# Two of eight experts computed for all tokens in the grouped mixtures, six gathered

## The diff under test

Experts 0 and 1 are no longer gathered. Their two layers are computed for all 2048 tokens, in eight pieces (expert, chunk of 512 tokens), from the turned and split activations of the router. VectorE multiplies each result by a gate that is zero for tokens that weren't sent to the expert or are over its 640, and adds it to x. The pieces stand in one common list of steps for all engines: some ahead of and between the table steps, one in each of the first four rounds of the loop. Six experts are gathered and scattered as before; their gathers start by halves. The tables of sums are cleared at the start of the block, x takes up half of the attention's output ahead of the routing, and the split of the router's input is made there too.

```diff
+DE = 2
...
+        keep = carve(P)
+        dgate = carve(NT * DE).rearrange("p (t e) -> p t e", t=NT)
...
+        hid_at = big_at[0]
+        dhid = [carve(HB * T).rearrange("p (h t) -> p h t", h=HB)]
         assert big_at[0] <= 12288
-        big_at[0] = 12288
-        back = [carve(NT * C).rearrange("p (t c) -> p t c", t=NT) for _ in range(2)]
-        xs_high = xTh[:].rearrange("p b t -> p (b t)")[:, 0:CAP]
-        xs_low = xTl[:].rearrange("p b t -> p (b t)")[:, 0:CAP]
+        back = [big[:, 2048 * u:2048 * u + 2048].rearrange("p (t c) -> p t c", t=NT) for u in range(2)]
+        big_at[0] = 14336
+        w2d = [carve(FF).rearrange("p (h c) -> p h c", h=HB) for _ in range(DE)]
+        dhid.append(carve(HB * T).rearrange("p (h t) -> p h t", h=HB))
+        xs_high, xs_low = bigr[:, 4096:4096 + CAP], bigr[:, 4096 + CAP:4096 + 2 * CAP]
+        wd_high, wd_low = ([bigr[:, at + 1024 * e:at + 1024 * e + FF] for e in range(DE)] for at in (5376, 5888))
...
+        def expert_order():
+
+            yield "all_first", (0,)
+            yield "all_first", (1,)
+            yield "tables", ()
+            yield "all_second", (0, 0)
+            yield "bases", ()
+            yield "all_second", (0, 1)
+            yield "all_second", (0, 2)
+            yield "place", (DE, 0)
+            yield "all_second", (0, 3)
+            yield "place", (DE, 1)
+            yield "others", ()
+            yield "all_first", (2,)
+            yield "place", (DE + 1, 0)
+            yield "all_second", (1, 0)
+            yield "place", (DE + 1, 1)
+            yield "keep", ()
+            for i in range(1, TB):
+                yield "all_second", (1, i)
+            yield "all_evict", (0,)
+            yield "all_evict", (1,)
+            yield "all_first", (3,)
+            yield "place", (DE + 2, 0)
+            yield "all_second", (2, 0)
+            yield "all_second", (2, 1)
+            yield "place", (DE + 2, 1)
+            yield "all_second", (2, 2)
+            yield "all_second", (2, 3)
+            yield "all_evict", (2,)
+            yield "all_first", (4,)
+            for i in range(TB):
+                yield "all_second", (3, i)
+            yield "all_evict", (3,)
+            yield "turn", (DE,)
+            yield "low", (DE,)
+            for e in range(DE, E):
+                d = 4 + e - DE
+                yield "first", (e, 0)
+                yield "first", (e, 1)
+                if e + 2 < E:
+                    yield "split", (e + 2,)
+                yield "second", (e, 0)
+                yield "evict", (e, 0)
+                if e + 3 < E:
+                    yield "place", (e + 3, 0)
+                if e + 1 < E:
+                    yield "turn", (e + 1,)
+                if d < 4 * DE:
+                    yield "all_second", (d, 0)
+                    yield "all_second", (d, 1)
+                if e + 1 < E:
+                    yield "low", (e + 1,)
+                yield "second", (e, 1)
+                yield "evict", (e, 1)
+                if e + 3 < E:
+                    yield "place", (e + 3, 1)
+                if d < 4 * DE:
+                    yield "all_second", (d, 2)
+                    yield "all_second", (d, 3)
+                    yield "all_evict", (d,)
+                if d + 1 < 4 * DE:
+                    yield "all_first", (d + 1,)
+
+        first_no, evict_no = {}, {}
+        for step in expert_order():
+            for names, no in ((("first", "all_first"), first_no), (("evict", "all_evict"), evict_no)):
+                if step[0] in names:
+                    no[step[1]] = len(no)
+        FIRSTS, EVICTS, GE = len(first_no), len(evict_no), E - DE
...
                 def weights2(e):
-                    k, u = E * m + e, e % 2
-                    if k >= 2:
-                        sp.wait_ge(s_yps, 2 * k - 2)
-                    sp.dma_start(w2[:, u], a["L1_ffn_moe_w2"][e].rearrange("(h p) c -> p h c", p=P)).then_inc(s_sw2[u], 16)
-
+                    u = e % 2
+                    if e >= DE + 2:
+                        sp.wait_ge(s_yps, EVICTS * m + evict_no[e - 2, 1] + 1)
+                    dst = w2d[e] if e < DE else w2[:, u]
+                    sp.dma_start(dst, a["L1_ffn_moe_w2"][e].rearrange("(h p) c -> p h c", p=P)).then_inc(s_sw2[u], 16)
+
+                of_tiles = lambda v: v.rearrange("(k p) c -> p k c", p=P)
+                for c in range(B):
+                    if m:
+                        sp.wait_ge(s_back[c], 32 * m)
+                zeros = mask_row[:, 0:C].unsqueeze(1).broadcast_to((P, NT, C))
+                for i in range(2):
+                    sp.dma_start(of_tiles(sums_d[B * T * i:B * T * i + B * T]), zeros).then_inc(s_m0, 16)
                 for e in range(2):
                     weights1(e)
+                sp.wait_ge(s_src, 4 * (first_src[s] + 1) + 1)
+                for e in range(2):
                     weights2(e)
-                of_tiles = lambda v: v.rearrange("(k p) c -> p k c", p=P)
                 for c in range(B):
                     sp.wait_ge(s_src, 4 * (first_src[s] + 1) + c + 1)
                     sp.dma_start(of_tiles(rows_d[T * c:T * c + T, 0:C]), xn[:, TB * c:TB * c + TB]).then_inc(s_rows, 16)
+                for e in range(2, DE + 2):
+                    weights1(e)
+                    weights2(e)
                 sp.wait_ge(s_gate, 2 * moe_no[s] + 2)
                 sp.dma_start(of_tiles(rows_d[:, C:C + E]), gate[:]).then_inc(s_rows, 16)
                 sp.dma_start(of_tiles(rows_d[:, C + E:ROW]), rt[:, 5]).then_inc(s_rows, 16)
-                zeros = mask_row[:, 0:C].unsqueeze(1).broadcast_to((P, NT, C))
-                for i in range(2):
-                    sp.dma_start(of_tiles(sums_d[B * T * i:B * T * i + B * T]), zeros).then_inc(s_m0, 16)
-                weights1(2)
-                for e in range(2, E):
+                weights1(DE + 2)
+                for e in range(DE + 2, E):
                     if e + 1 < E:
                         weights1(e + 1)
                     weights2(e)
-                for v in s_sum:
...
-                    k, u = E * m + e, (E * m + e) % 3
-                    pool.wait_ge(s_idx, k + 1)
-                    if k >= 3:
-                        pool.wait_ge(s_ye, 2 * (k - 2))
+                    k = GE * m + e - DE
+                    if e >= DE + 3:
+                        pool.wait_ge(s_ye, EVICTS * m + evict_no[e - 3, 1] + 1)
                     for h, (b0, nb) in enumerate(HALVES):
+                        pool.wait_ge(s_idx, 2 * k + h + 1)
                         for i in range(b0, b0 + nb):
-                            pool.indirect_dma_start(xg[u][:, i], None, rows_d,
-                                                    bass.IndirectOffsetOnAxis(take_at[:, e, i:i + 1], 0)).then_inc(s_xg[u][h], 16)
+                            pool.indirect_dma_start(xg[k % 3][:, i], None, rows_d,
+                                                    bass.IndirectOffsetOnAxis(take_at[:, e, i:i + 1], 0)).then_inc(s_xg[k % 3][h], 16)
 
                 def scatter(e):
-                    k, u = E * m + e, e % 2
-                    if e == 0:
+                    k = GE * m + e - DE
+                    if e == DE:
                         pool.wait_ge(s_m0, 32 * (m + 1))
                     if k >= 2:
-                        pool.wait_ge(s_sum[u], 16 * SB * (k // 2))
+                        pool.wait_ge(s_sum[k % 2], 16 * SB * (k // 2))
                     for h, (b0, nb) in enumerate(HALVES):
-                        pool.wait_ge(s_ye, 2 * k + h + 1)
+                        pool.wait_ge(s_ye, EVICTS * m + evict_no[e, h] + 1)
                         for i in range(b0, b0 + nb):
                             pool.indirect_dma_start(sums_d, bass.IndirectOffsetOnAxis(put_at[:, e, i:i + 1], 0),
-                                                    ey[u][:, i], None).then_inc(s_sum[u], 16)
+                                                    ey[k % 2][:, i], None).then_inc(s_sum[k % 2], 16)
 
                 pool.wait_ge(s_rows, 16 * (B + 2) * (m + 1))
-                for e in range(3):
+                for e in range(DE, DE + 3):
                     gather(e)
-                for e in range(E):
+                for e in range(DE, E):
...
+                def layer1(step, cols, high, low_, x_high, x_low):
+                    for j in range(HB):
+                        n = HB * (FIRSTS * m + first_no[step]) + j
+                        if n >= 3:
+                            pe.wait_ge(s_hid, n - 2)
+                        o, fs = psum[n % 3][:, 0:cols], slice(P * j, P * j + P)
+                        mm(o, high[:, fs], x_high, start=True, stop=False)
+                        mm(o, high[:, fs], x_low, start=False, stop=False)
+                        mm(o, low_[:, fs], x_high, start=False, stop=True).then_inc(s_fps, 1)
+
+                def all_first(d):
+
+                    e, c = divmod(d, B)
```

(205 more changed lines are left out.)

26 lines of the change are left out of this document (6 added, 20 removed).

## The program it belongs to

```python
def _forward(hidden_states, ...):
    ...
    x = _ln(hidden_after_attn, ln2_weight, ln2_bias).reshape(-1, H)
    N = S * B
    probs = jax.nn.softmax(x.astype(jnp.float32) @ router_weight, axis=-1)
    top_p, top_i = jax.lax.top_k(probs, TOP_K)
    top_p = top_p / jnp.sum(top_p, -1, keepdims=True)
    ...
    cap = int(np.ceil(N * TOP_K / N_EXP * CAP_F))
    keep = within < cap
    slot = jnp.where(keep, sorted_exp * cap + within, N_EXP * cap)
    ...
    exp_in = padded_tokens.reshape(N_EXP, cap, H)
    act = jax.nn.gelu(jnp.einsum('ech,ehf->ecf', exp_in, moe_w1), approximate=False)
    exp_out = jnp.einsum('ecf,efh->ech', act, moe_w2).reshape(N_EXP * cap, H)
    weighted = exp_out * padded_probs[:, None].astype(exp_out.dtype)
    moe = jnp.zeros((N, H), exp_out.dtype).at[padded_ids].add(weighted)
    return hidden_after_attn + moe.reshape(S, B, H)
```

## Baseline

| | |
|---|---|
| time, median of 3 | 1202.15 us (1202.08 to 1207.43) |
| time of the profiled execution | 1201.89 us |
| its span | 1200.1 us |
| TensorE busy | 950.5 us (79%) |
| VectorE busy | 839.9 us (70%) |
| ScalarE busy | 507.0 us (42%) |
| POOL busy | 264.1 us (22%) |
| mean granted TensorE clock | 0.879 |

### Its profile

The page is one execution under the profiler, slowest core; times in us unless marked ns, Lnnn a source line. Parts: engine busy times, 40 slices in busy tenths (PEclk is TensorE's granted clock), DMA queues, the critical chain, the costliest instruction groups (busy, mean ns, idle before and its releaser), DMA issues.

```text
span 1200.1 us, 15921 instructions
## 1 busy us (share of the span) xinstructions
PE 950.5 (79%) x5135; PEld 752.6 (63%) x5135; DVE 839.9 (70%) x2211; ACT 507.0 (42%) x955; POOL 264.1 (22%) x281
## 2 busy tenths in 40 slices
PE   4999999779999979999995574997388537558982
PEld 4788887546666667888874273986143534548872
DVE  6788888758888667887878856551664977756532
ACT  2677776126656646777761011543100101114441
POOL 1000000423332210000002013677100010106773
PEclk9999999869999979999997775999599778757997
DMA  5321221043232103222200014452400000052644
GB/s 150 108 88 52 70 98 43 1 132 106 80 99 62 54 1 108 88 70 64 76 19 1 0 36 117 84 100 62 112 0 1 1 0 1 1 128 69 97 83 131
DMA packets 74762, 77.70 MB, mean 65 GB/s; under 512 B 15108, under 2 KB 57512, under 8 KB 72648
## 3 DMA queue, kind: packets, MB, share of 16 engines
q1 hardware_dynamic: 69512, 65.59, 18.1%
q0 software_dynamic: 5184, 11.28, 5.6%
HBM read 57.58 MB, written 21.36 MB: 66 GB/s over the span
## 4 chain that ended last, share of the span: by engine, by line
PE 64%; DVE 16%; POOL 6%; issue 5%; DMA 4%; ACT 3%; SPq 1%; POOLq 0%; DVEq 0%; ACTq 0%
PE psum_all L716 5%; PE psum_all L717 5%; PE psum_all L718 5%; PE psum_all L703 5%; PE psum_all L704 5%; PE psum_all L705 5%; PE psum_all L870 4%; PE psum_all L978 4%; PE psum_all L890 3%; PE psum_all L858 3%; POOL sums L627 3%; POOL big L615 3%; DVE small L1227 2%; PE psum_all L676 2%; PE psum_all L687 2%
## 5 line engine op out<-in xcount | busy, mean ns | idle before, releaser
L1113 ACT ACTIVATE big<-psum_all,b1T 128x512 f32<-128x512 f32 x256 | 179.8, 702 | 85.0 <-PE psum_all L705 84.9
L644 POOL TENSOR_TENSOR rstd<-veps,mhalf 128x8 f32<-128x8 f32 x20 | 35.2, 1758 | 635.0 <-DVE veps L1234 635.0
L1113 ACT ACTIVATE bigr<-psum_all,b1T 128x512 fp32r<-128x512 f32 x192 | 133.9, 697 | 0.0
L1491 DVE CUSTOM_DVE_ANT_0 masked<-psum_all,mask_row 128x512 bf16<-128x512 f32 (+3 forms) x256 | 113.2, 487 | 24.5 <-PE psum_all L870 24.1
L1424 DVE TENSOR_TENSOR bigr<-big,bigr 128x512 fp32r<-128x512 f32 x192 | 120.9, 685 | 0.0
L1136 ACT ACTIVATE big<-psum_all 128x512 f32<-128x512 f32 (+1 forms) x192 | 89.0, 530 | 67.3 <-PE psum_all L858 66.4
L716 PE MATMUL psum_all<-bigr,w2h 128*128 128x512 f32 x256 | 102.1, 399 | 4.8 <-DVE bigr L1427 4.8
L703 PE MATMUL psum_all<-xTh,w1h 128*128 128x512 f32 x256 | 103.5, 404 | 0.0
L704 PE MATMUL psum_all<-xTl,w1h 128*128 128x512 f32 x256 | 102.4, 400 | 0.0
L705 PE MATMUL psum_all<-xTh,w1l 128*128 128x512 f32 x256 | 102.1, 399 | 0.0
L717 PE MATMUL psum_all<-bigr,w2h 128*128 128x512 f32 x256 | 100.1, 391 | 0.0
(11 more groups left out here) (241 smaller groups left out, 2075.5 us busy)
## 6 DMA issues: line engine op xcount, KB each, us to landing
big<-gates SPq DMA_DIRECT2D x16, 1024.0 KB, 4.6
w<-in_L_ffn_W_dram SPq DMA_DIRECT2D x32, 256.0 KB, 3.1
w<-in_L_ffn_moe_w_dram SPq DMA_DIRECT2D x32, 256.0 KB, 5.1
bigr<-qaug SPq DMA_DIRECT2D x16, 256.0 KB, 3.2
sums<-mask_row SPq DMA_DIRECT2D x4, 1024.0 KB, 7.8
big<-sums SPq DMA_DIRECT2D x16, 256.0 KB, 5.3
rows<-xn SPq DMA_DIRECT2D x8, 256.0 KB, 2.4
qaug<-xTh SPq DMA_DIRECT2D x6, 256.0 KB, 3.0
```

The lines of the kernel that those rows point to most:

```text
L1113: act_of = lambda dst: A(dst, psum[h][:], ACT.Relu, bias=bias)
L1491: V.tensor_tensor_reduce(masked[:, k % 2, 0:w], psum[k % 3][:, 0:w], mask_row[:, T - w:T], 1.0, -3.0e38, ALU.add, ALU.max, mrow[n_ % 2][:, ...
```

## Measured

Slower: a run takes 0.59% more time than it did.

The kernel after the change took 1210.52 us (median of 12 runs) beside 1203.39 us of the kernel before: a ratio of 1.0059, interval 1.0040 to 1.0078, so about 7 us slower. The profiled execution has a span of 1206.6 us beside 1200.1 us. Of these 6.5 us, 2.8 have arrived when block F turns its attention output into x (42.06 against 39.27 us past the thousand), and 3.7 come in F itself.

What follows compares the result with a forecast made beforehand. TensorE was to replace POOL as the bound: 32 us more work per grouped stage, 27 hidden, POOL ending near 1186 us instead of 1184. The sum was +2 us per stage, two stages; forecast 1205 us, range 1191 to 1218.

Steps and rivals of the forecast that it cites:

- POOL bounds the grouped blocks before, at 1.3 us a transfer, and 20 transfers fewer are 26 us: Grouped stages: POOL, issuing 80 indirect transfers at about 1.3 us, is the bound; dropping 20 saves about 26 us per stage.
- TensorE gets 32 us more per block, 27 of them are hidden, and it ends near 1181 us in block F: TensorE, each grouped stage: eight pieces cost 52 us, two gathered experts 19.6; 27 us hidden, end near 1181 us.
- about 25 (14, 3 and 8): TensorE's free time: 14 us between 1060 and 1080 us, some 3 up to 1088.7 us, perhaps 8 in the loop.
- the clock, for which the prediction had 2 us: TensorE around the tables: work there at the higher clock gives 2 us, part of the 27 us hidden.
- Behind the last matmul POOL needs about 5 us, and ends near 1186 us: Stage end: an eviction and about four or five scatters follow TensorE's last matmul; POOL ends near 1186 us instead of 1184.
- The extra work of VectorE ahead of the routing moves the first gather by some 2 us: Ahead of the routing: input split and two more weight splits move the first gather some 2 us, costing only filling.
- The strongest way to a slower end: evictions behind the routing's exponential, and banks handed over late: Table wait and loop: ScalarE evictions and late PSUM handovers leave the wait unfilled; 7 us per stage, 1216 us.
- The forecast of +2 us per block: Each of the two grouped stages: the net of all terms is 2 us slower.
- within 0.5%: Whole kernel: the time stays within 0.5% of the kernel before; chance 0.38.
- the slower side: Whole kernel: the change makes it slower, beyond the 0.5% band; chance 0.35.

## Looking back

### Why the prediction was right, and where its sum was off

The main cause: TensorE's work. With two of eight experts computed for all 2048 tokens, in eight pieces per block (one expert, 512 tokens), TensorE became what sets the end of both grouped blocks, D and F, and it got a little more work than it had free time. Without the pieces, and with six experts gathered, the kernel took 1154.05 us: the transfers saved were worth 49 us. The pieces then cost 56.5 us. With half of their second layer left out, 1.79 us of TensorE work each, a loop round with a piece in it became 1.78 us shorter and the kernel took 1188.98 us instead of 1210.52.

*POOL bounds the grouped blocks before, at 1.3 us a transfer, and 20 transfers fewer are 26 us.* Right, within 1.5 us. Without the pieces the kernel was 24.5 us per block faster than before; POOL then stood idle 6.5 us before its first scatter in block F, and 3.4 us before the change. With all eight experts gathered again and the rest of the change kept, the kernel took 1202.21 us, and POOL's stretch in block F was 106.8 us, as before.

*TensorE gets 32 us more per block, 27 of them are hidden, and it ends near 1181 us in block F.* Right in what is left over, 5 us, but not in its parts. The first half of the last expert's second layer ended at 1183.8 us, in a block that had started 2.8 us later than before, so at 1181.0 us counted from the same start, against 1175.8 us before. TensorE's waits in the block fell from 26.5 to 6.0 us, which hides 20.5 us, where the prediction had about 25 (14, 3 and 8). The rest goes with the clock, for which the prediction had 2 us: TensorE's busy time in the block rose by 25.7 us (101.5 to 127.2) and not by 32. The clock stood at the high level (1.00, 2.4 GHz) from 1069 us, after TensorE had been busy nearly all the time since 1060 us. In the kernel before it had stood at the low one (0.50, 1.2 GHz) until 1094 us. So the placements ahead of the loop took TensorE 4.4 us instead of 8.6, and the first layer of the first gathered expert 3.9 us instead of 6.1. That the two errors met in the sum is luck.

The Trainium skill, "TensorE: Matmul & The Clock Gate", section "What's actually happening", has it that the low clock is the default and activity of the array releases it; the trace agrees, as the granted clock went from 0.50 to 1.00 behind TensorE's work in both kernels, some 25 us earlier with the pieces. The Trainium skill, "TensorE: Matmul & The Clock Gate", section "Back-to-back issue gap", gives about 216 ns for the gap of one isolated matmul of 512 columns at the high clock and about 131 ns in a sustained stream. Here such a matmul took 0.23 us in a stream of them (0.43 us at the low clock), a little more than the first figure and far from the second.

*Behind the last matmul POOL needs about 5 us, and ends near 1186 us.* This is the step that was mis-sized. In block F it took 7.6 us from the end of the first half of the last expert's second layer (1183.82 us) to the end of the last scatter (1191.41 us): 0.8 us to the end of the eviction, 0.7 us of issue, and five transfers of 1.28 us less their last gap, 6.1 us. The point that the prediction called the end of TensorE's last expert, 1175.8 us, was the end of its first half only; the second half ran 1.8 us longer, and all five scatters come behind the first half's eviction. Before, the same stretch was 8.2 us, so the change won 0.6 us there and not 3. So POOL ended 4.6 us later than before in block F, counted from the block's start, and 4.9 us in D, where 2 were forecast. What follows gave back 0.9 us in F (15.2 us from the last scatter to the end, 16.1 before) and 1.6 in D, where the read-back of the sums takes 3.4 us of the chain and took 5.3; why isn't shown, and the prediction hadn't counted on it. That leaves 3.7 and 3.3 us, 7 us where 4 were forecast. The other 2.5 us between 1205 and 1210.5 don't come from the change: the prediction's own sum on 1202.15 us is 1206 and not 1205, and the kernel before took 1203.39 us beside the kernel after, 1.2 us more than at first.

*The extra work of VectorE ahead of the routing moves the first gather by some 2 us.* It didn't. Counted from the start of the block it was 0.7 us earlier. It now starts after the first half of the first placement; that this made up for the extra work is read from the code and wasn't tested alone.

*The strongest way to a slower end: evictions behind the routing's exponential, and banks handed over late.* Neither shows as more than 0.4 us in the trace. What TensorE still waited for around the tables were VectorE's steps, 2.5 us once.

The forecast of +2 us per block is 0.3% of the time, so "within 0.5%" had the largest chance, 0.38. The measured 0.59% (0.40 to 0.78) lies just beyond, on the slower side, which had 0.35. With the tail at its full length, 2.6 us more per block, the sum would have stood on that side at 0.8%.

What the sum couldn't see is that amount isn't all. With one expert computed for all tokens and seven gathered, POOL has 13 us of transfers less, and yet with all four pieces ahead of the loop over the experts the kernel took 1198.22 us: POOL stood idle 4.5 and 9.9 us until TensorE had worked them off. With two of them in the loop it took 1189.32 us. The changed kernel, with two experts computed for all tokens, has idle times of POOL like these (4.6 and 12.6 us), but its chain runs through TensorE, which has the longer list.

The POOL rows are read with care at their end. The Trainium skill, "Perfetto Trace Analysis", section "DMA Instruction — SWDGE (GPSIMD)", says that the profiler closes such an instruction when its descriptors are made and not when the data has moved. The trace agrees: the last scatter's row ends at 1191.41 us, while the chain shows its transfer until 1192.69 us (1190.44 and 2.25).

### What to carry to other kernels

When work moves from one engine to another, add up both engines' lists for the stretch, with the idle time that the receiving engine has there, and compare the two ends; here 49 us were taken away and 56.5 us came back, and half the share (one expert instead of two) took 1198.22 and 1189.32 us where the kernel before took 1202.96 and 1201.94. Then ask what the other engine waits for while the new work is done: work that fills one engine's wait at the head of a loop puts off the first result that the other one needs. And count the tail from the first half of the last result to the end, transfer by transfer.

### What was not expected of the hardware

Taking two of three matmuls from the first layer of the pieces, whose four results share three PSUM banks, didn't give two thirds of its time: the four evictions of 512 columns took 2.07 us, and the layer went from 2.8 to 1.5 us, not to 0.9. On this path the full three-matmul layer is only 0.7 us above what ScalarE needs.
